# A state-space tower in eight blocks: y summed in quarters in half a PSUM bank, and later stages moved into the banks set free

### Which function is being tuned?

```python
h = einsum('bijf,hf->bijh', x, W).mean(-1) ...; h = concat([cls, h])          # 128 x 65 x 64
z = _ln(_ln(_layernorm(h), ln1_g, ln1_b), mln_g, mln_b) @ w_in                 # xm, res: 128 wide each
xc = silu(conv(xm));  dt, Bm, Cm = split(xc @ w_xproj);  delta = softplus(dt @ w_dt + b_dt)
dA = delta x A;  dB_u = delta * xc x Bm                                       # per state n of 48
dA_cumsum = exp(cumsum(shifted(dA)[:, ::-1]))[:, ::-1]
xs = cumsum(dB_u * dA_cumsum) / (dA_cumsum + 1e-12)
y = (einsum('bldn,bln->bld', xs, Cm) + xc * D) * silu(res)
x = x + y @ w_out                                                             # x1
f = relu(_ln(x) @ fc1_w * bn1_s + bn1_b);  fr = rfft(f, axis=1)
xre, xim = relu(fr mixed by Wr, Wi + rb, ib);  x = x + irfft(...) @ fc2_w * bn2_s + bn2_b
h = h + x;  h = h + moe(_layernorm(h))                                        # top 2 of 8 experts
```

### Which lines change?

y is summed a quarter of the channels at a time (12 steps) in half a bank, and each quarter is gated in place in `gate2` as soon as it is complete. du and the scan's input take turns in two pairs of banks, so that a new group's du is pulled in the last step of the group before. u has two buffers. One of the freed banks (`aside`) takes the last token's sums, the logits, the experts' sums and the spectral part, which goes in four quarters instead of two halves. The last token's first products are made inside their own block (`OWN`), and the LN after the scan and the spectral part have new places, from place 13 instead of 64. Not shown: the rest of the schedule, the stages mix, fc2 and their copies on ScalarE, which are cut in quarters in the same way, the waits that guard shared buffers, and index changes.

```diff
-EARLY = """yg:3 tail_U:0 tail_A:3 tail_dBu:5 tail_a:5 tail_ax:2 tail_x:2 tail_z:2 tail_y:10 yg_last:12 proj:14 x1:16
-    hx:11 hx_b:21""".split()
...
-LATE = """ln3_c:64 ln3_s:65 ln3_v:65 ln3_r:65 ln3_d:66 f0_a:68 f0_b:69 f0_out:70 dft0:72 dft0_out:71 mix0:72
-    mix0_out:73 fc20:75 fc20_out:74 f1_a:77 f1_b:77 f1_out:76 dft1:79 dft1_out:77 mix1:80 mix1_out:81
-    fc21:85 fc21_out:84 idft:85 hA:87 ln4_c:88 ln4_s:90 ln4_v:91 ln4_r:90 ln4_d:90 logits:93 logits_out:91
-    hid0:94 hid0_out:94 route0:95 hid1:94 hid1_out:95 route1:95 hid2:95 hid2_out:95 route2:95 hid3:96
...
+EARLY = """yg3:3 tail_ax:0 tail_x:0 tail_z:0 tail_y:9 yg_last:12 proj:13 x1:15 hx:8 hx_b:16""".split()
...
+LATE = """ln3_c:13 ln3_s:16 ln3_v:16 ln3_r:16 ln3_d:17 f0:17 f0_out:21 dft0:25 dft0_out:25 mix0:26 mix0_out:28 fc20:30
+    fc20_out:31 f1:34 f1_out:34 dft1:34 dft1_out:36 mix1:38 mix1_out:40 fc21:49 fc21_out:49 f2:51 f2_out:50
+    dft2:52 dft2_out:54 mix2:54 mix2_out:56 fc22:58 fc22_out:58 f3:59 f3_out:59 dft3:60 dft3_out:60 mix3:60
+    mix3_out:61 fc23:62 fc23_out:62 idft:64 hA:65 ln4_c:67 ln4_s:68 ln4_v:69 ln4_r:70 ln4_d:70 logits:71
+    logits_out:71 hid0:71 hid0_out:71 route0:72 hid1:76 hid1_out:74 route1:72 hid2:78 hid2_out:78 route2:72
+    hid3:78 hid3_out:81 route3:72 gelu0:81 pair_exp:84 route4:83 route5:83 comb0:82 comb0_out:91 comb1:93
...
+OWN = """yg0:40 yg1:75 tail_U:78 tail_A:81 tail_dBu:105 tail_a:131 yg2:114""".split()
...
-        u = sb("u", [128, T])
+        u = sb("u", [128, 2, T])
...
-        psDU, psX, psY, side = ps[:, 0:2, :], ps[:, 2:4, :], ps[:, 4:6, :], ps[:, 6:8, :]
-
-        psY4 = psY.rearrange("p b (q c) -> p (b q) c", c=QM)
+        scan0, scan1, wide_y, side = (ps[:, 2 * k:2 * k + 2, :] for k in range(4))
+        psY, aside = ps[:, 4, 0:QM], ps[:, 5, :]
+
+        def du_banks(n):
+
+            return (scan0, scan1)[n // NG % 2]
+
+        def x_banks(n):
+
+            return (scan0, scan1)[(n // NG + (n % NG < NG - 1)) % 2]
+
+        def spectral_bank(k, b):
+            return ps[:, (5, 0, 2, 4)[k], :] if final(b) else aside
 
...
+                    if name in OWN:
+                        work[name](i, ip)
...
-            def yg_main(b, p):
-                dve.wait_ge(s["w_added"], (b + 1) * DST)
-                dve.wait_ge(s["z_added"], (b + 1) * ONCE)
-                dve.tensor_tensor(head(yg[:, :]), psY.rearrange("p b (e l) -> p (b e) l", l=GRID),
-                                  head(gate2[:, p, :]), ALU.mult).then_inc(s["yg_ready"], 1)
+            def yg_part(q):
+                def stage(b, p):
+
+                    dve.wait_ge(s["w_added"], b * DST + (q + 1) * QSTEPS)
+                    dve.wait_ge(s["z_added"], b * ONCE + seen((q + 1) * QSTEPS - 1))
+                    to = head(gate2[:, p, :])[:, q * IQ:(q + 1) * IQ, :]
+                    dve.tensor_tensor(to, img(psY, GRID), to, ALU.mult).then_inc(s["yg_ready"], 1)
+                return stage
+
+            for q in range(4):
+                work[f"yg{q}"] = yg_part(q)
 
...
-                    dve.tensor_tensor(img(flat(psX), GRID), img(flat(psDU), GRID), head(Bt[:, ip, n % NG, :]), ALU.mult)\
+                    dve.tensor_tensor(img(flat(x_banks(n)), GRID), img(flat(du_banks(n)), GRID), head(Bt[:, ip, n % NG, :]), ALU.mult)\
...
-                    to = xs[:, p, :] if on_pool(n) else flat(psX)
+                    to = xs[:, p, :] if on_pool(n) else flat(x_banks(n))
...
+                def spectral_in(b, p):
+                    o = spectral_bank(k, b)
+                    if k == 0:
+                        pe.wait_ge(s["post_done"], b * 2 + 1)
+                        pe.wait_ge(s["yg_last"], b + 1)
+                    elif not final(b):
+                        pe.wait_ge(s["gmat_ready"], b * 4 + k)
+                    mm(o[0:L, :], ones3[:, :], bias3[:, :], stop=False)
+                    for e in range(IQ):
+                        t = (k // 2 * IQ + e) * L
+                        last = mm(o[0:L, e * 128:(e + 1) * 128], h3[lo(k % 2), t:t + L], fc1s[lo(k % 2), :], start=False)
+                    last.then_inc(s["f_ready"], 1)
+
+                def dft(b, p):
+                    o, of = spectral_bank(k, b), fT_of(k, b)
+                    pe.wait_ge(s["fT_ready"], b * 4 + k + 1)
+                    for e in range(IQ):
+                        last = mm(o[:, e * F2:(e + 1) * F2], of[:, e * 128:(e + 1) * 128], w("dft"))
+                    last.then_inc(s["dft_ready"], 1)
+
...
-                    last = mm(psY4[rows(t), g // 4, :], folded(g), rhs[:, t * QM:(t + 1) * QM], start=False, stop=False)
+                    last = mm(psY[rows(t), :], folded(g), rhs[:, t * QM:(t + 1) * QM], start=False, stop=False)
                 return last
 
...
+            def pull_du(i, ip, g):
+                for c in range(2):
+                    last = pulled(du_banks(NG * g)[:, c, :], g, (g // 4 + c) % 4, head(du[:, ip, :])[:, c * HI:(c + 1) * HI, :])
+                last.then_inc(s["du_set"], 1)
+
             def iteration(i, ip, pre, post):
-                pe.wait_ge(s["du_moved"], (i + 1) * 48)
                 for n in range(DST):
-                    N = i * DST + n
-                    if n % NG == 0:
-                        g = n // NG
-                        at_least(pe, "dBu_done", N)
-                        for c in range(2):
-                            last = pulled(psDU[:, c, :], g, (g // 4 + c) % 4, head(du[:, ip, :])[:, c * HI:(c + 1) * HI, :])
-                        last.then_inc(s["du_set"], 1)
+                    g, q = n // NG, n // QSTEPS
                     side_work_at(3 * n, work, i, ip, pre, post)
                     if n >= 3 or post:
                         add_z(i, n - 3)
                     side_work_at(3 * n + 1, work, i, ip, pre, post)
-                    if n == 2:
-                        if post:
-                            pe.wait_ge(s["yg_ready"], i)
-                        for q in range(4):
-                            for t in range(4):
-                                mm(psY4[rows(t), q, :], diag(q), head(u[:, :])[:, t * IQ:(t + 1) * IQ, :],
-                                   start=q % 2 == 0, stop=False)
+                    if n % NG == NG - 1 and (g + 1 < ND or pre):
+                        if on_pool(n - 1):
+                            pe.wait_ge(s["x_done"], i * DST + n)
+                        else:
+                            pe.wait_ge(s["once_done"], both_count(i, n - 1))
+                        if g + 1 < ND:
+                            pull_du(i, ip, g + 1)
+                        else:
+                            pe.wait_ge(s["du_moved"], i * 48 + 96)
+                            pull_du(i + 1, 1 - ip, 0)
+                    if n % QSTEPS == 2:
+                        if q or post:
+                            pe.wait_ge(s["yg_ready"], i * 4 + q)
+                        for t in range(4):
+                            mm(psY[rows(t), :], diag(q), head(u[:, ip, :])[:, t * IQ:(t + 1) * IQ, :], stop=False)
                     if n >= 2 or post:
                         add_w(i, n - 2)
                     side_work_at(3 * n + 2, work, i, ip, pre, post)
 
```

More of the change, by code:

```diff
@@ L79 @@
+OWN = """yg0:40 yg1:75 tail_U:78 tail_A:81 tail_dBu:105 tail_a:131 yg2:114""".split()
+TURNS = [(name, int(turn)) for name, turn in (entry.split(":") for entry in EARLY + PRE + LATE + OWN)]
+EARLY, PRE, LATE, OWN = ([entry.split(":")[0] for entry in stages] for stages in (EARLY, PRE, LATE, OWN))
+STAGES = EARLY + PRE + LATE + OWN
 SECOND = ("v1_err", "v1_log", "v1_sum", "v1_du")
-SPECTRAL = [f"{name}{h}{part}" for name, parts in (("f", ("_a", "_b", "_out")), ("dft", ("", "_out")), ("mix", ("", "_out")),
-                                                   ("fc2", ("", "_out"))) for h in range(2) for part in parts]
@@ L82 @@
-LAST = EARLY + LATE[:LATE.index("f0_a")] + SPECTRAL + LATE[LATE.index("idft"):]
+SPECTRAL = [f"{name}{k}{part}" for name in ("f", "dft", "mix", "fc2") for k in range(4) for part in ("", "_out")]
+LAST = EARLY + LATE[:LATE.index("f0")] + SPECTRAL + LATE[LATE.index("idft"):]
 LOG_EXP = "natural_log_exp_and_others"
@@ L163, in build @@
         x_end = sb("x_end", [128, 2, DST, BI])
-        a_last = sb("a_last", [128, DST, BI])
-        dBu_last = sb("dBu_last", [128, DST, BI])
+        tail = sb("tail", [128, 2 * DST * BI])
+        a_last, dBu_last = (tail[:, k * DST * BI:(k + 1) * DST * BI].rearrange("p (n e) -> p n e", e=BI) for k in range(2))
         y_last = sb("y_last", [128, BI])
-        yg = sb("yg", [128, T])
         x1 = sb("x1", [128, TH])
@@ L205, in build @@
         delta = share("pre", T + 1)
-        dsum = share("pre", T)
+        dsum = s_log2
         mean_h = delta[:, 0:128]
-        h3 = share("post", TH)
+        used["spectral"] = used["pre"]
+        h3 = share("spectral", TH)
+        hA = h3
+        ri = share("spectral", IQ * 2 * NFREQ)
+        xx = share("spectral", IQ * 2 * NFREQ)
+        fT = tail[0:L, 0:BANK]
```

(98 more changed lines are left out.)

141 lines of the change are left out of this document (70 added, 71 removed).

### What did one profiled run look like?

How to read it: one execution, slowest core, us unless ns; L and a number is a source line. 1 busy time by engine, 2 the same in 40 slices (tenths; PEclk the granted TensorE clock), 3 DMA queues, 4 the chain that set the end, 5 groups by cost and what they waited for, 6 DMA issues and landing times.

```text
span 2163.6 us, 32537 instructions
## 1 busy us (share of the span) xinstructions
PE 1502.8 (69%) x11694; PEld 703.8 (33%) x11694; DVE 1684.7 (78%) x1339; ACT 1390.5 (64%) x1809; POOL 1675.1 (77%) x789
## 2 busy tenths in 40 slices
PE   5375667576877767586776767767776866677775
PEld 3141124242433324242242423423242422133253
DVE  2578997889888887788878797778978889888802
ACT  3476557777486665777667774767657776567623
POOL 0489988969888787887889687886989878987810
PEclk8585558776787667776687766866687766566666
DMA  1724532434324432444424343343334343322200
GB/s 70 183 71 118 136 99 61 107 90 106 98 66 117 112 94 58 112 98 101 104 60 107 90 103 82 80 117 90 90 84 116 96 104 85 74 66 68 51 6 6
DMA packets 66846, 193.32 MB, mean 89 GB/s; under 512 B 14448, under 2 KB 22640, under 8 KB 66416
## 3 DMA queue, kind: packets, MB, share of 16 engines
q1 hardware_dynamic: 66672, 191.09, 35.8%
HBM read 172.96 MB, written 13.84 MB: 86 GB/s over the span
## 4 chain that ended last, share of the span: by engine, by line
PE 36%; DVE 19%; POOL 17%; issue 13%; ACT 12%; DMA 1%; POOLq 0%; DVEq 0%; SPq 0%; ACTq 0%
PE ps L1087 36%; POOL wz L563 9%; DVE xs L1061 8%; POOL m L570 5%; DVE ps L1052 4%; ACT a L807 2%; ACT m L816 2%; DVE ps L1061 1%; ACT ln L617 1%; POOL room L372 1%; DVE ps L1071 1%; DVE m L1074 1%; POOL room L377 1%; DVE room L939 1%; POOL room L381 1%
## 5 line engine op out<-in xcount | busy, mean ns | idle before, releaser
L563 POOL TENSOR_TENSOR wz<-xs,Ct 128x1024 f32<-128x1024 f32 x336 | 745.9, 2220 | 250.1 <-DVE xs L1061 170.7
L1061 DVE TENSOR_TENSOR_SCAN xs<-a,ps 128x1024 f32<-128x1024 f32 x336 | 768.0, 2286 | 126.1 <-ACT a L807 65.9
L570 POOL TENSOR_TENSOR m<-m,wz 128x1024 f32<-128x1024 f32 x336 | 792.5, 2359 | 43.4 <-ACT m L816 13.0
L816 ACT ACTIVATE m<-dsum_t,eps_col,Ahalf 128x1024 f32<-128x1024 f32 x384 | 474.5, 1236 | 316.2 <-PE ps L1087 309.1
L1052 DVE TENSOR_TENSOR ps<-ps,Bt 128x1024 f32<-128x1024 f32 x384 | 472.7, 1231 | 58.5 <-PE ps L1087 40.5
L807 ACT ACTIVATE a<-delta_t,Aneg 128x1008 f32<-128x1008 f32 x384 | 431.0, 1122 | 10.3 <-DMA delta_t<-delta_scratch 10.2
L1087 PE MATMUL ps<-m,pack 128*32 128x256 f32 x3072 | 324.4, 516 | 63.3 <-POOL m L570 61.1
L1087 PE MATMUL ps<-wz,pack 128*32 128x256 f32 x2688 | 298.5, 528 | 79.5 <-POOL wz L563 79.4
L1087 PE MATMUL ps<-du,pack 32*128 32x512 f32 x512 | 207.9, 899 | 168.1 <-DVE ps L1052 138.1
L1087 PE MATMUL ps<-room,pack 128*32 128x260 f32 (+5 forms) x1050 | 234.8, 531 | 118.4 <-ACT room L751 40.9
L1087 PEld LDWEIGHTS ps<-room,pack 128*32 128x32 f32 (+4 forms) x1050 | 114.8, 202 | 234.6 <-ACT room L751 61.8
(11 more groups left out here) (190 smaller groups left out, 1593.8 us busy)
## 6 DMA issues: line engine op xcount, KB each, us to landing
delta_t<-delta_scratch SPq DMA_DIRECT2D x128, 520.0 KB, 4.8
dsum_t<-dsum_scratch SPq DMA_DIRECT2D x128, 520.0 KB, 6.4
Bt<-bc_scratch SPq DMA_DIRECT2D x24, 520.0 KB, 8.0
Ct<-bc_scratch SPq DMA_DIRECT2D x24, 520.0 KB, 8.0
room<-x_dram SPq DMA_DIRECT2D x16, 512.0 KB, 6.4
delta_scratch<-room SPq DMA_DIRECT2D x8, 520.0 KB, 6.4
dsum_scratch<-room SPq DMA_DIRECT2D x8, 520.0 KB, 5.7
bc_scratch<-room SPq DMA_DIRECT2D x8, 390.0 KB, 3.1
```

The source lines that it names most:

```text
L563: pool.tensor_tensor(img(wz[:, p, :], GRID), img(xs[:, p, :], GRID), head(Ct[:, ip, n % NG, :]), ALU.mult).then_inc(s["w_done"], 1)
L570: pool.tensor_tensor(m[:, n % 3, :], m[:, n % 3, :], wz[:, p, :], ALU.mult)\
L816: act.activation(img(m[:, n % 3, :], GRID), head(dsum_t[:, g % 2, :]), ACT.Tanh, scale=Ahalf[:, n:n + 1], bias=eps_col[:, 3:4]).then_inc(s ...
L1061: dve.tensor_tensor_scan(to, a[:, p, :, :].rearrange("p e l -> p (e l)"), flat(psX), 0.0, ALU.mult, ALU.add).then_inc(s["x_done"], 1)
```

### How long did it take before?

| | |
|---|---|
| median of 3 runs | 2164.49 us (2160.51 to 2169.69) |
| the profiled execution's own time | 2165.42 us |
| its span in the profile | 2163.6 us |
| mean granted TensorE clock | 0.705 of full speed |
| TensorE matmul busy | 1502.8 us, 69% |
| VectorE busy | 1684.7 us, 78% |
| ScalarE busy | 1390.5 us, 64% |
| Pool busy | 1675.1 us, 77% |
| L563 on Pool, 336 times | 745.9 us, 2220 ns each |
| L570 on Pool, 336 times | 792.5 us, 2359 ns each |
| L1061 on VectorE into xs, 336 times | 768.0 us, 2286 ns each |
| L1052 on VectorE, 384 times | 472.7 us, 1231 ns each |

### What happened to the run time?

Change in run time: +0.40%.

| | before | after |
|---|---|---|
| median | 2164.49 us (21 runs) | 2173.82 us (21 runs, 2159.96 to 2180.14) |
| ratio after / before | | 1.0040, 95% interval 1.0029 to 1.0050 |
| span of the profiled execution | 2163.6 us | 2158.1 us |
| mean granted clock in it | 0.705 | 0.731 |
| the page's idle time of ScalarE before the Tanh factor | 316.2 us | 378.3 us |

The change made the kernel 9.3 us slower, where 47 us less were forecast.

A forecast was written before the change was run, and what follows sets the result against it. The prediction took the scan loop as bound by Pool and VectorE handing over to each other, neither alone, with some 250 us idle. Terms -20, -21, -14, -4 and +12 took 2164 us down 47 to 2117 us, range 2050 to 2172.

The forecast's parts named there:

- half of VectorE's wait for the pull of du counts: Scan loop, start of a channel group: VectorE's 40.5 us wait for du falls away, half counted, -20 us.
- A thinner crowd on TensorE behind the early stages: Scan loop: spectral part moved off states 22 to 29, so ScalarE waits less for TensorE; 2 us per iteration, -14 us.
- The seam between two blocks: Between blocks: Pool's idling, the y gate and last token's products mostly move inside the block; 3 us from seven seams, -21 us.
- Leaving the last token's products out of the end: After the last state: the last token's products and exponential leave the chain, -4 us.
- Three more gates a block: Each block: three added gates, each waiting for its quarter's last sum, about 0.5 us each, +12 us.
- The case on the other side: Early stages: spectral part alongside, H and x1 sum ahead of later x1; 8 us per iteration, 2175 us; slower 0.10.
- The reading of the loop: Six full iterations: 1490 us, Pool and VectorE 83% busy each, some 250 us idle, all the change can take.

### Why was the prediction wrong?

The kernel was to fall by 47 us, to 2117 us, and rose by 9.3 us, to 2173.8 us. Why it did not get faster: the idle time of the loop moved to other steps. Over the six full iterations of the profiled executions steps 24 to 35 got 57.8 us shorter and steps 3 to 5 and 18 to 23 together 81.6 us longer, and Pool's idle time is 254.3 us before and 253.9 us after. Why it got slower: the sum of H and x1 was placed on Pool so far ahead of x1 that Pool waited for it in every block (32.8 us against 9.5). With that sum and ScalarE's shift of it put one step later the kernel took 2156.9 us, 17 us less, and stood 8 us below the kernel before. Some 10 of the 17 us are seen in steps 3 to 5 of six iterations (118.0 to 107.9 us); the rest is not placed.

**The step that failed first: half of VectorE's wait for the pull of du counts, 20 us saved.** The wait did fall away (40.5 us to under 10). But with the early pull alone in the old kernel the time rose by 10 us, to 2174.9, though the wait fell to 10.4 us. In the new arrangement the same early pull is worth 46 us: undone there, the kernel took 2219.8 us and VectorE waited 71.2 us for it. So a wait's length does not give its price. The rest of the change cost 55 us under the late pull, and the early pull pays back 46 us of them. The new neighbours may make TensorE late for a late pull, as it now has the spectral part beside the early stages. Where the time lies fits that (of the 42 us that six iterations of the profiled executions differ by, 36 are in steps 3 to 23), but it was not tried by itself.

**A thinner crowd on TensorE behind the early stages, 14 us saved.** Wrong in sign: ScalarE's wait for TensorE's sums grew from 309.1 to 371.1 us. It was also the wrong measure, as with the spectral part left out of the kernel before that wait grew too, to 352.8 us. The spectral part had little to give: left out of the kernel before, it shortened the loop by 8.7 us, and in the steps where most of it lies leaving it out took off 15.7 us in the old place and 16.7 us in the new one, over six iterations. Pool's idle time in the old steps 24 to 35, 115.1 us over six iterations, is 100.2 us without it. So most of it belonged to what else stood there (by the schedule, the inverse transform, the second LN, the logits, the routing and the experts). When these were spread it fell to 52.9 us, and in steps 18 to 23, which now hold the inverse transform, the second LN and the logits, it rose from 7.2 to 46.8 us.

**The seam between two blocks, 3 us each.** Right in sign, over-sized: over six iterations steps 0 to 2 fell from 100.4 to 92.6 us, 1.3 us each, and Pool's idle time in them from 23.1 to 15.9 us. Steps 3 to 5, right behind, took 4.7 us more each.

**Leaving the last token's products out of the end, 4 us.** The stretch behind the last scan fell by 1.2 us, from 114.5 to 113.3.

**Three more gates a block, 12 us.** No such cost showed. With the three gates left out the kernel was 9 us slower, not faster, and the reason is open.

**The case on the other side.** It named the sum of H and x1 standing on Pool ahead of a later x1, and the crowd beside the early stages, at 8 us for each of seven iterations, and gave 2175 us (2117 and 56 are 2173). The mechanism is the right one, but that the measured 2173.8 us meet its number is luck. The sum in front of Pool was worth 17 us of the 56, 2.4 us for each of seven iterations, and the gains that the case set against its 56 us were not 47 us: without that sum's wait the change gained 8 us.

**The reading of the loop.** The prediction took 1490 us for six full iterations. They last 1515.7 us from the first scan of the first to that of the last block; the idle time that it read, some 250 us, is right to 5 us.

The sum of the terms failed as a method. Each was taken from a wait in the old order and added up, while every engine works through its instructions in a fixed order here; a shorter wait only lets an engine reach its next wait sooner. What stays open: which part of the 55 us that the new arrangement costs without the early pull is the single bank, and which the new neighbours; and why leaving work out (the gates) slowed it.

### What carries over to other kernels?

In a loop that three engines hand on to each other, price a removed wait by what the next engine was doing then, and look whether that engine had slack; taking away VectorE's wait for the pull cost 10 us in the old order and saved 46 us in the new one. Before work is moved to a quieter place, leave it out and see what it costs where it is: here 8.7 us of a 1740 us loop. Look at the granted clock of that run too, as it fell with the work. And after a new schedule, read the list of waits for one that did not exist before: one stage of Pool's, with the shift that hangs on it, was worth 17 us, twice the 8 us that the change gains without it.

### What did the runs show of the hardware?

The time of the changed kernel goes with TensorE's granted clock. Its 21 runs lie close to a line from 2160.0 us at a mean of 0.731 to 2180.1 us at 0.707, about 8 us for each 0.01. One stretch shows how. Steps 21 to 23 (inverse transform, second LN, logits) of two neighbouring iterations of the profiled execution:

```profile
427.74:447.58 19.84, 15.37 (x129) 8.38 (x128) 17.19 (x24) 15.63 (x20) 13.30 (x6) 0.83 0.45 107
677.73:700.05 22.32, 19.68 (x139) 10.80 (x138) 17.20 (x23) 16.38 (x21) 12.95 (x6) 0.71 0.39 90
```

At 0.83 they take 19.84 us, at 0.71 22.32 us, for the same work; VectorE's busy time is equal. The trace has the clock at 0.5 (1.2 GHz) or at 1.0 (2.4 GHz), and a mean of 0.71 has more of the lower. So 2.5 us of this stretch go with the clock. In the profiled execution four of the six full iterations have the short form; with the sum of H and x1 one step later it was one of six, which is where that profile lost 7.8 us in steps 18 to 23. A single profile stood 14 us off the median here.

VectorE's small operations on SBUF got longer beside Pool's. One line of the profile for each of two: the rounding behind softplus's exponential (128 x 520) and the addition of the routing (65 x 16). The first fence is after, the second before, where the same operations are L928 and L1023. Durations are least, median and most in ns.

```profile
L962 DVE TENSOR_SCALAR room<-room x16: 424/1006/2262, 58.9 to 1666.1; 128x520 f32<-128x520 f32 x16
...
L1066 DVE TENSOR_SCALAR room<-room x8: 171/2102/2268, 461.6 to 2119.9; 65x16 f32<-65x16 f32 x8
```

```profile
L1023 DVE TENSOR_SCALAR room<-room x8: 170/171/171, 482.9 to 2125.4; 65x16 f32<-65x16 f32 x8
...
L928 DVE TENSOR_SCALAR room<-room x16: 417/427/695, 59.8 to 1658.7; 128x520 f32<-128x520 f32 x16
```

An addition over 16 columns takes 0.17 us in all eight blocks before, where none of Pool's operations runs beside it. After, it takes 2.1 to 2.3 us in the seven blocks in which it starts while a product of Pool's runs, and 0.17 us in the eighth. In iteration 5 it begins 0.27 us after Pool's and ends when that ends:

```profile
1476.81 2.35 POOL L599 TENSOR_TENSOR m<-m,wz 128x1024 f32<-128x1024 f32 x1
1477.08 2.11 DVE L1066 TENSOR_SCALAR room<-room 65x16 f32<-65x16 f32 x1
```

The two lines together are busy 24 us longer than before (32.3 us against 8.5), and this is waiting that is booked as work. Whether it lengthens the kernel was not tried. The Trainium skill, "SBUF — State Buffer", section "SBUF: two separate sides", says that VectorE and GpSimd share a pair of ports under an exclusive lock, held for a whole instruction, for VectorE operations in a two-port mode, or with two SBUF inputs against a GpSimd operation that reads SBUF. This trace agrees as far as the blocking goes, with 2.11 us for an operation of 0.17 us; which mode the addition ran in it does not show.
